# Feed-forward over flat groups of 512 tokens instead of single images

**Profiler page.** The page is one execution under the profiler, slowest core; times in us unless marked ns, Lnnn a source line. Parts: engine busy times, 40 slices in busy tenths (PEclk is TensorE's granted clock), DMA queues, the critical chain, the costliest instruction groups (busy, mean ns, idle before and its releaser), DMA issues. The chain is left out here.

```text
span 5637.4 us, 129701 instructions
## 1 busy us (share of the span) xinstructions
PE 3242.2 (58%) x35528; PEld 2716.1 (48%) x35528; DVE 4669.0 (83%) x8202; ACT 3970.5 (70%) x10319; POOL 1691.3 (30%) x3223
## 2 busy tenths in 40 slices
PE   7999983333211111111115888887620299999998
PEld 7999971111100000000004666665420299999998
DVE  6888878888899999999998999997469766666663
ACT  3444436767799999999997999997667455555553
POOL 6777751111000000000004666664000133333331
PEclk9999985555555555555555555555555599999999
DMA  6777767777422222222223444444877511111111
GB/s 182 220 222 221 222 182 183 183 181 183 114 67 65 65 68 65 67 65 65 68 63 93 130 131 133 132 130 150 238 217 208 158 54 54 54 53 53 54 54 33
DMA packets 432209, 687.78 MB, mean 122 GB/s; under 512 B 50764, under 2 KB 324112, under 8 KB 431952
## 3 DMA queue, kind: packets, MB, share of 16 engines
q1 hardware_dynamic: 413744, 610.30, 37.4%
q10 hardware_dynamic: 18432, 77.08, 5.3%
HBM read 377.10 MB, written 310.08 MB: 122 GB/s over the span
## 5 line engine op out<-in xcount | busy, mean ns | idle before, releaser
L775 ACT ACTIVATE ex<-n_out,sc 98x196 f32<-98x196 uint8 x3072 | 1361.1, 444 | 101.5 <-DVE n_out L813 101.4
L512 PE MATMUL ps_s<-qki_in 16*98 16x196 bf16 x3072 | 217.9, 380 | 1262.5 <-DVE n_out L813 1254.1
L512 PEld LDWEIGHTS ps_s<-qki_in 16*98 16x98 bf16 x3072 | 94.6, 173 | 1385.8 <-DVE n_out L813 1369.8
L813 DVE SCALAR_TENSOR_TENSOR n_out<-ps_s,sc,max 98x1568 uint8<-98x1568 f32 x384 | 710.8, 1851 | 13.7
L957 PE MATMUL ps_at<-identb,at 98*98 98x98 bf16 x6144 | 602.5, 286 | 174.9 <-DVE at L869 122.4
L957 PEld LDWEIGHTS ps_at<-identb,at 98*98 98x98 bf16 x6144 | 540.6, 198 | 313.7 <-DVE at L869 264.1
L801 DVE TENSOR_REDUCE rowmax<-ps_s 98x8 f32<-98x1568 f32 x384 | 683.5, 1780 | 3.6 <-PE ps_s L512 3.6
L1536 ACT ACTIVATE gT<-ps_u,b 128x196 f32<-128x196 f32 x768 | 283.3, 420 | 533.4 <-PE ps_u L1472 533.4
L911 ACT ACTIVATE c_ex<-n_in,sc 98x1568 f32<-98x1568 uint8 x384 | 601.4, 1603 | 33.6 <-DMA n_in<-scratch_n 30.9
L869 DVE TENSOR_SCALAR at<-c_ex,rowsum 98x196 bf16<-98x196 f32 x1920 | 600.7, 375 | 5.5 <-ACT c_ex L911 5.5
L775 ACT ACTIVATION_READ_ACCUMULATOR ex<-n_out,sc (+1 forms) x3072 | 571.5, 186 | 0.0
(11 more groups left out here) (199 smaller groups left out, 10590.2 us busy)
## 6 DMA issues: line engine op xcount, KB each, us to landing
xp<-in_x ACTq DMA_DIRECT2D x128, 588.0 KB, 4.3
scratch_n<-n_out SPq DMA_DIRECT2D x128, 450.2 KB
n_in<-scratch_n SPq DMA_DIRECT2D x128, 450.2 KB
scratch_qk<-qk SPq DMA_DIRECT2D x128, 294.0 KB, 5.1
qkf<-scratch_qk SPq DMA_DIRECT2D x512, 73.5 KB, 3.0
scratch_qki<-qki_out SPq DMA_DIRECT2D x128, 294.0 KB, 2.5
qki_in<-scratch_qki SPq DMA_DIRECT2D x128, 294.0 KB, 2.8
scratch_ctx<-cx SPq DMA_DIRECT2D x128, 294.0 KB, 2.9
```

Source lines behind the costliest of these rows:

```text
L512: mm = nc.tensor.matmul(ps[:, 2 * j + c, 0:S], qki[32 * j:32 * j + DH, g * S + c * P:g * S + (c + 1) * P], qki[32 * j:32 * j + DH, (G + g) ...
L775: ins = nc.scalar.activation(ex[:, (par + g) % 2, k * S:(k + 1) * S], n[:, par, g, k * S:(k + 1) * S], ACT.Exp, scale=p.col("neg_s_unit", ...
L813: nc.vector.scalar_tensor_tensor(out=n[:, par, g, :].rearrange("p (n s) -> p n s", s=S), in0=ps_s[:, slot, :, 0:S], scalar=p.col("neg_s_f" ...
```

**Old kernel.**

| what | value |
|---|---|
| median of 2 runs | 5645.57 us |
| the profiled execution's own time | 5639.16 us |
| its span in the trace | 5637.4 us |
| busy in the span: TensorE, VectorE, ScalarE, GpSimd | 58%, 83%, 70%, 30% |
| mean granted TensorE clock (1 is full speed) | 0.671 |

**Computes.**

```python
h = _L0_tok_ref(x, L0_tok_W, L0_tok_b)                       # (128, 196, 192)
h = h + _L0_attn_ref(_layernorm(h, axis=-1), L0_attn_w_in, L0_attn_w_out)
h = h + _L0_ffn_ref(_layernorm(h, axis=-1), ...)
# end of attention:
r = fake_quant(y) + fake_quant(x)
rn = (r - mean) / jnp.sqrt(var + BN_EPS)                     # mean, var over batch and tokens
return fake_quant(rn)
# feed-forward:
cls_tokens = x[:, :NCLS]                                     # NCLS = 6
patch_tokens = x[:, NCLS:]
patch_out = _gelu(patch_tokens @ moe0_W1 + moe0_b1) @ moe0_W2 + moe0_b2   # 192 -> 768 -> 192, exact gelu
```

**Patch.**

- Feed-forward: the tokens are taken as one flat list of 25088, in 49 groups of 512 (4 subgroups of 128). The 192 features are split 128 + 64; the upper 64 are stacked as high part over low part in one 128-deep operand, so up is 5 matmuls of 512 columns for each of 6 hidden blocks. Down reads high and low weights side by side: one matmul of 384 columns and one of 192 for each hidden block and subgroup, and two sums in place of one. ScalarE writes the gelu twice (high part and full), and rounds the residual; VectorE takes the low parts of the normalised group; its order interleaves the pieces.
- The weights are loaded and split in a block of their own before the loop.
- `h0` and `r` lie flat in scratch memory. The class tokens are kept from the residual phase by a GpSimd copy for each image, and are turned, normalised and turned again in the experts phase, which now also loads `a2`.
- Scores phase: the wait for the tails stands ahead of the matmuls that use them, not ahead of the image.
- Context phase: one factor of `1.0 - 2.0 ** -23` is dropped. The search for a maximum uses shared semaphores.

```diff
@@ scores, TensorE @@
                 def body(b, par, left):
                     pe.wait_ge(ints_ready, done(b))
-                    pe.wait_ge(tails_ready, done(b))
...
                             for h in range(8, 12):
                                 head(ps, 2 * (h // 2 - J), par, h, range(128, 192), 64 * (h % 2))
+                            pe.wait_ge(tails_ready, done(b))
@@ context @@
-                step(nc.vector.tensor_scalar(p.col("c_f"), p.col("c_f"), 1.0 - 2.0 ** -23, None, ALU.mult))
@@ feed-forward, TensorE @@
-                def up(b, q):
+                def up(g, q):
                     par = q % 2
...
-                            for i, (ws, xs) in enumerate(((w1_hi, lnT_hi), (w1_lo, lnT_hi), (w1_hi, lnT_lo))):
...
-                                for m in range(2):
-                                    mm = nc.tensor.matmul(ps_u[:, slot, f % 2, 0:S], ws[:, m, f * 128:(f + 1) * 128],
-                                                          xs[:, par, m * S:(m + 1) * S],
-                                                          start=(m == 0 and i == 0), stop=(m == 1 and i == 2))
+                    pe.wait_ge(t_split, done(g))
+                    for f in range(FC):
+                        if f >= 3:
+                            pe.wait_ge(gelu_ready, FC * g + f - 2)
...
+                        parts = ((w1a_hi, t1_hi), (w1a_lo, t1_hi), (w1a_hi, t1_lo), (w1b_hi, t2), (w1b_lo, t2))
+                        for i, (ws, xs) in enumerate(parts):
+                            mm = nc.tensor.matmul(ps_u[:, f % 3, :], ws[:, cols], xs[:, par, :],
+                                                  start=(i == 0), stop=(i == 4))
                         mm.then_inc(hidden_ready, 1)
...
-                            for i, (xs, ws) in enumerate(((gT_hi, w2_hi), (gT_hi, w2_lo), (gT_lo, w2_hi))):
-                                mm = nc.tensor.matmul(ps_o[:, par, c * D:(c + 1) * D],
-                                                      xs[:, par, f, c * P:(c + 1) * P], ws[:, f, :],
-                                                      start=(f == 0 and i == 0), stop=(f == FC - 1 and i == 2))
-                    mm.then_inc(down_ready, 1)
+                    pe.wait_ge(gT_split, FC * g + FC)
+                    for t in range(SUB):
+                        if t >= 2 or not is_first(g):
+                            pe.wait_ge(o_ready, 4 * g + t - 1)
                         for f in range(FC):
+                            toks = slice(t * 128, (t + 1) * 128)
+                            nc.tensor.matmul(ps_o[:, t % 2, 0:2 * D], gT_hi[:, par, f, toks],
+                                             w2hl[:, f].rearrange("p a e -> p (a e)"),
+                                             start=(f == 0), stop=False)
+                            mm = nc.tensor.matmul(ps_o[:, t % 2, D:2 * D], gT_lo[:, par, f, toks], w2hl[:, f, 0, :],
+                                                  start=False, stop=(f == FC - 1))
+                        mm.then_inc(down_ready, 1)
@@ feed-forward, ScalarE @@
+                def copy_ln(g, q):
...
+                    nc.scalar.copy(t1_hi[:, par, :], ps_l[:, 0, :])
+                    nc.scalar.activation(t2_top[:], ps_l[:, 1, :], ACT.Copy, scale=lower[:]).then_inc(t_hi_ready, 1)
...
+                    for f in range(FC):
+                        act.wait_ge(hidden_ready, FC * g + f + 1)
+                        if f >= 3:
+                            act.wait_ge(gT_split, FC * g + f - 2)
...
+                        nc.scalar.activation(gT_hi[:, par, f, :], ps_u[:, f % 3, :], ACT.Gelu, bias=b1[:, f:f + 1])
+                        nc.scalar.activation(gT[:, f % 3, :], ps_u[:, f % 3, :], ACT.Gelu, bias=b1[:, f:f + 1]
+                                             ).then_inc(gelu_ready, 1)
@@ feed-forward, VectorE @@
+                def combine(g, q, t):
...
+                    dve.wait_ge(down_ready, 4 * g + t + 1)
+                    nc.vector.tensor_tensor(o[:, par, t, :], ps_o[:, t % 2, D:2 * D], h[:, q, t, :],
+                                            ALU.add).then_inc(o_half, 1)
+                    dve.wait_ge(o_half, 4 * g + t + 1)
+                    nc.vector.tensor_tensor(o[:, par, t, :], ps_o[:, t % 2, 0:D], o[:, par, t, :],
+                                            ALU.add).then_inc(o_ready, 1)
...
+                def body(g, q, left):
+                    following, after = (g + 1, (q + 1) % 4), (g + 2, (q + 2) % 4)
                     if left >= 2:
+                        residual(*after)
+                    if left >= 1:
+                        split_g(*following, 0)
+                        split_g(*following, 1)
+                    if left >= 2:
+                        norm(*after)
+                    if left >= 1:
+                        for f in range(2, FC):
+                            split_g(*following, f)
+                    combine(g, q, 0)
+                    if left >= 2:
+                        split_ln(*after)
+                    combine(g, q, 1)
                     if left >= 3:
+                        cast_r(g + 3, (q + 3) % 4)
+                    combine(g, q, 2)
+                    combine(g, q, 3)
```

More of the change, by code:

```diff
@@ L1263, in _, with body @@
             def _(pool):
-                pool.wait_ge(top_ready, 1)
+                give(pool, (cls_kept, 2))
+                def body(b, par, left):
+                    pool.wait_ge(r_ready, done(b))
+                    nc.gpsimd.tensor_copy(p.rcls[:, :, :, bass.ds(b, 1)].rearrange("p m i a -> p m (i a)"),
+                                          r[:, par, :].rearrange("p (m s) -> p m s", m=2)[:, :, 0:NCLS]
+                                          ).then_inc(cls_kept, 1)
+                images(pool, B, body)
+                pool.wait_ge(top_ready, nth)
                 nc.gpsimd.partition_all_reduce(topall[:], top[:], 128, ABSMAX).then_inc(topall_ready, 1)
@@ L1318, in phase_ffn, with sb, _ @@
+GROUP, SUB = 512, 4
 def phase_ffn(p):
-    nc, d, B = p.nc, p.dram, p.B
-    p.clsT = p.persistent("clsT", [E, 2, NCLS, B])
-    p.a1 = p.persistent("a1", [E, 5, 2, FC * 128])
-    p.a2 = p.persistent("a2", [128, 5, FC, D])
+    nc, d = p.nc, p.dram
+    N = p.B * S
+    groups = N // GROUP
+    out = d["out"].rearrange("b s e -> (b s) e")
+    assert groups * GROUP == N
+    p.a1 = p.persistent("a1", [E, 5, 2, FC * 128])
+    w1a_hi, w1a_lo = (p.persistent(n, [128, FC * 128], F32R) for n in ("w1a_hi", "w1a_lo"))
+    w1b_hi, w1b_lo = (p.persistent(n, [128, FC * 128], F32R) for n in ("w1b_hi", "w1b_lo"))
+    w2hl = p.persistent("w2hl", [128, FC, 2, D], F32R)
+    b1, b2 = p.persistent("b1", [128, FC]), p.persistent("b2", [128, SUB * D])
+    with ExitStack() as ctx:
+        def sb(name, shape, dt=F32):
+            return ctx.enter_context(nc.sbuf_tensor(name, shape, dt))
+        w1, w2 = sb("w1", [128, 2, FC * 128]), sb("w2", [128, FC, D])
+        weights_loaded, high_ready, weights_ready = (p.sem("f_weights_loaded"), p.sem("f_high_ready"),
+                                                     p.sem("f_weights_ready"))
+        with nc.Block() as block:
+            @block.sync
+            def _(sp):
+                for t, n in ((w1[:].rearrange("p m f -> p (m f)"), "w1"), (b1[:], "b1"),
+                             (w2[:].rearrange("p f e -> p (f e)"), "w2")):
+                    sp.dma_start(t, d[n]).then_inc(weights_loaded, 16)
+                sp.dma_start(b2[:], d["b2"].broadcast_to([128, SUB * D])).then_inc(weights_loaded, 16)
+            @block.scalar
+            def _(act):
+                act.wait_ge(weights_loaded, 64)
+                nc.scalar.copy(w1a_hi[:], w1[:, 0, :])
+                nc.scalar.copy(w1b_hi[:], w1[:, 1, :]).then_inc(high_ready, 1)
+            @block.vector
+            def _(dve):
+                dve.wait_ge(weights_loaded, 64)
+                nc.vector.memset(w1b_lo[64:128, :].bitcast(F32), 0.0)
+                nc.vector.tensor_copy(w2hl[:, :, 0, :], w2[:]).then_inc(high_ready, 1)
+                dve.wait_ge(high_ready, 2)
+                nc.vector.tensor_tensor(w2hl[:, :, 1, :], w2[:], w2hl[:, :, 0, :].bitcast(F32), ALU.subtract)
+                nc.vector.tensor_tensor(w1a_lo[:], w1[:, 0, :], w1a_hi[:].bitcast(F32), ALU.subtract)
+                nc.vector.tensor_tensor(w1b_lo[0:64, :], w1[0:64, 1, :], w1b_hi[0:64, :].bitcast(F32),
+                                        ALU.subtract).then_inc(weights_ready, 1)
+                dve.wait_ge(weights_ready, 1)
@@ L1347, in phase_ffn @@
[L1347 to L1354, removed]
+        t1_hi, t1_lo = sb("f_t1_hi", [128, 2, GROUP], F32R), sb("f_t1_lo", [128, 2, GROUP], F32R)
@@ L1355, in phase_ffn @@
+        r_loaded = parity_sems(p, "f_r_loaded")
+        h0_loaded = [p.sem(f"f_h0_loaded{q}") for q in range(4)]
+        out_stored = parity_sems(p, "out_stored")
         front_steps, rn_rounded, rn_ready, rn_turned = (p.sem("f_front_steps"), p.sem("rn_rounded"),
@@ L1390, in _, with load @@
```

(130 more changed lines are left out.)

307 lines of the change are left out of this document (131 added, 176 removed).

**Predicted.** TensorE was taken to set the feed-forward pace, with VectorE close behind. From 5640 us, 315 off the loop, 27 added around it and 15 off for the later tail wait gave about 5335 us, range 5265 to 5425.

**After the run.** Faster: a run takes 5.1% less time than it did.

The changed kernel takes 5361.84 us (median of 2 runs, 5354.77 to 5368.91) against 5645.57 us: a ratio of 0.9493, 95% interval 0.9455 to 0.9532, 284 us less. The profiled execution took 5354.77 us, with a span of 5353.0 us.

A forecast was written before the change was run, and what follows sets the result against it.

The forecast's parts named there:

- TensorE's work: Feed-forward: TensorE needs 14.6 us per 512-token group, up 6.6 instead of 10.5, down 6.7 instead of 8.5, transposes about 1.3.
- What was compared: Feed-forward before the change: TensorE sets the pace, 8.4 us an image, so 22.0 us per 512 tokens.
- handing to and fro: Feed-forward: TensorE and VectorE handing buffers to each other makes a group 15.5 us, where TensorE needs 14.6 us.
- The group: Feed-forward: 15.5 us for each group of 512 tokens, 49 groups 760 us, 315 us less.
- VectorE would not be in the way: Feed-forward: VectorE comes close at 13 to 14 us a group, about 40 instructions, against TensorE's 14.6 us.
- strongest way to the other side: Feed-forward: VectorE's turns open TensorE gaps, clock stays 1.2 GHz; group 29 us, kernel about 6000 us; chance of slower 0.04.
- The costs around the loop: Class tokens' normalisation and expert weights in the last phase about +17 us; separate weight block and narrower DMA rows +10 us.
- The later wait for the tails: Largest-score search: waiting later for GpSimd's tail copies may give up to 60 us of TensorE's 144; counted as 15 us.

**Why the prediction was right, and where it was off.**

The prediction was about 5335 us (5265 to 5425), the measured time 5361.84 us. The main cause is as it was put, and the experiments bear it out: TensorE sets the pace of the feed-forward loop, and its own work on 512 tokens fell from 20.5 to 15.2 us because its matmuls are fewer and wider; its pauses fell from 1.4 to 0.8 us besides. Cutting up's matmuls of 512 columns into four of 128, with everything else of the change kept, gave 5669.29 us: the whole gain of 284 us was gone.

- **TensorE's work.** Forecast 14.6 us a group: up 6.6, down 6.7, transposes 1.3. Measured 15.2 us: up 7.1, down 7.0, transposes 1.1. The mis-sized term is up: 0.22 us were taken for 512 columns, 0.233 us were measured. That down came out near is in part luck: 0.17 us were taken for the matmul of 384 columns and 0.11 for that of 192, and they measured 0.20 and 0.09 us from start to start.
- **What was compared.** The 22.0 us of the kernel before were read as time in which TensorE sets the pace, at 286 of 300 us busy. 1.4 us of them were pauses, once an image, for VectorE's normalised image; start to start they are longer than the idle time that the busy share shows. The 15.5 us forecast had 0.9 us for handing to and fro and 0.8 us were measured, so the forecast of the gain did not suffer from it.
- **The source of the gain on up.** The prediction counted times per matmul and named no cause for the 0.11 us of a narrow one. With pieces of 128 columns a matmul still took 0.112 us, as one of 196 had, and one of 192 with 98 weight columns took 0.09 us: the load of 128 weight columns sets that floor, not the columns behind it. Streaming 512 columns behind each load hides it. With the passes put back as before in the new groups (a sixth up matmul and three down matmuls of 192 columns for each hidden block) the phase took 901.4 us, against 1098.0 us before and 811.5 us in the changed kernel. So of its 286 us, 90 came from fewer passes: five up instead of six, and one down matmul of 384 columns for two of 192. The other 197 us came with the wide groups, about 70 of them as pauses of TensorE that no longer occur; why they do not was not tested.
- **VectorE.** Forecast 13 to 14 us a group; measured 13.9 us (520 of 600 us busy, 15.99 us a group). That it came out so near is in part luck: 1.4 us of it is one instruction held up by GpSimd, which was not in the forecast, and without GpSimd's bias sum VectorE was busy 12.7 us a group. ScalarE: near 10 forecast, 9.5 measured.
- **The group.** Forecast 15.5 us with handing to and fro, measured 15.99: 15.2 of work and 0.8 of pauses for VectorE. Most of the pauses came from GpSimd: its bias sum of 3.43 us held one of VectorE's instructions up (2.07 us instead of 0.68), and without that sum (and so without the bias in the result) the phase fell by 27 us from 811.5 to 784.4 us. The loop from the first up matmul gained 299 us where 315 were forecast.
- **That VectorE would not be in the way** was forecast from its busy time, and holds only by its order; that its turns could open gaps in TensorE was named as the strongest way to the other side. With the same instructions in a plain order, low parts and sums not interleaved, the kernel took 5536.49 us: 175 of the 284 us gone, an estimated two thirds of it in TensorE's pauses (3.2 instead of 0.8 us a group), the rest in a lower clock.
- **The costs around the loop.** Class tokens and expert weights in the last phase: +17 forecast, +9.7 measured. Weight block and narrower DMA rows: +10 forecast; the way to the first up matmul got 8.9 us longer, and the phases that store narrower rows (embedding 814.4 to 814.1 us, residual 291.0 to 289.8 us) show no cost.
- **The later wait for the tails.** In the search for the largest score TensorE's wait for GpSimd's copies was moved behind the matmuls that do not need them. It was counted at 15 us and gave 0.7 in that phase: a step that failed. The wait for GpSimd, 144 us on TensorE, turned into one for ScalarE's casts of 171 us; TensorE's idle time stayed at 347 us. The prediction had named the reason, ScalarE waiting for DMA (167 us before, 168 after), and still put a gain in the sum.
- **The way to the other side**, a clock that stays at 1.2 GHz, did not come: granted clock 1.00 in the loop. With VectorE's instructions in the plain order a part of it is seen: a pause of about 3.2 us a group, and after 36 of 47 of them a clock of one half for some 3.4 us, which brought the mean to 0.93 from 4600 to 5430 us.

Gains forecast too high (16 us on the loop, 14 us on the tails) less costs forecast too high (7 us on the last phase, 1 us on the way in) make 22 of the 27 us by which the prediction was low; the other 5 us are of the size by which executions differ.

**What to carry to other kernels.**

Compare the spacing of matmuls with the columns they stream: where narrow matmuls start at the same interval whatever their width, look for the weight load as what sets the pace; here 196 columns cost no less than 128, and 512 cost about twice as much. Count pauses from start to start of the matmuls, on both sides of the comparison: the busy share hid part of them. After such a gain look at the next engine: its order, not only its busy time, decides whether TensorE waits, and here pauses of 3 us cost again through the clock. An added-work experiment tells how much pause there is: what it costs less than its own time was idle before. A releaser that is removed buys nothing if the one behind it comes at the same time; read what the waiting engine would wait for next.

**What the runs showed of the hardware that was not expected.**

- In a row of up or down matmuls with 128 weight columns of fp32r each, one starts 0.11 us after the last, for 128, 192 and 196 columns alike; with 98 weight columns it is 0.09 us at 192 columns. At 512 columns it was 0.233 us. In pairs of 384 and 192 columns the two starts are 0.20 and 0.09 us apart, so the 0.11 us is not a least distance between any two.
- GpSimd's sum over 768 elements took 3.43 us in most groups, and 1.80 us in the first, where VectorE stood idle beside it. Three VectorE instructions with two inputs in SBUF, back to back, the first of them begun before it, kept their 0.68 us. The one that came after a pause took 2.07 us and ended 0.55 us after GpSimd's sum in 48 of 49 groups, as if it had stood until then. Without GpSimd's sum none took longer than 0.69 us. The Trainium skill, "GPSIMD Engine Reference", section "Specifications", says the two engines share their SBUF interfaces and contend where VectorE has two SBUF inputs; the traces agree.
- In the plain order the granted clock fell to one half within 0 to 1.7 us after TensorE had resumed from a pause of about 3.2 us, not during the pause, and returned about 3.4 us later with TensorE busy throughout. It fell after 36 of 47 such pauses. The pauses of 0.6 us once an image in the kernel before left it at 1.00.
